# Six discarded weight products ahead of the last transposes in five of a batch's eight runs

### What is the reference?

```python
xn = ln(x, g_norm)                                   # x: (8, 512, 512) f32
q = (xn @ Wq).reshape(b, n, 16, 64).transpose(0, 2, 1, 3)
k, v = split(xn @ Wkv)                               # one head of 64, a null key and value in front
q, k = l2norm(q) * q_scale, l2norm(k) * k_scale
sim = einsum('bhid,bjd->bhij', q, k) * 8.0 + attn_bias
attn = softmax(where(causal, neg, sim), axis=-1)
out = einsum('bhij,bjd->bhid', attn, v)
x = x + ln(out.transpose(0, 2, 1, 3).reshape(b, n, 1024) @ Wout, g_out)
```

### What does the change do?

In runs 1, 2, 3, 5 and 6 of each batch entry TensorE computes six products of the query weights with themselves, 128 rows against 512 columns each, into `ps_o`, after the third filling place and before `pt` 4. Nothing reads them: `pv` starts `ps_o` anew. Ahead of them TensorE waits until the previous pair's result has left `ps_o`.

```diff
 OH_AT, OL_AT = 19, 19
+WARM_RUNS, WARM = (1, 2, 3, 5, 6), 6
 PT_BY_DVE = (1, 2)
...
+            def keep_warm(b, p):
+
+
+                wait(pe, o_drained, at(b, PAIRS, p))
+                for i in range(WARM):
+                    pe.matmul(ps_o[:], wq_hi[:, i % KC, 0:P], wq_hi[:, i % KC, 0:N], start=True, stop=True)
...
                     elif what == "pt" and exists(b):
+                        if i == GROUPS - 1 and p in WARM_RUNS:
+                            keep_warm(b, p)
                         turn_probs(b, p, i)
```

### What does the profiler show before the change?

The page is one execution under the profiler, slowest core; times in us unless marked ns, Lnnn a source line. Parts: engine busy times, 40 slices in busy tenths (PEclk is TensorE's granted clock), DMA queues, the critical chain, the costliest instruction groups (busy, mean ns, idle before and its releaser), DMA issues.

```text
span 1209.9 us, 21419 instructions
## 1 busy us (share of the span) xinstructions
PE 1008.2 (83%) x5472; PEld 677.9 (56%) x5472; DVE 798.8 (66%) x2118; ACT 598.7 (49%) x1657; POOL 646.8 (53%) x1255
## 2 busy tenths in 40 slices
PE   0665879899888979898888978898897979899778
PEld 0342446576565746575465755566565755567446
DVE  7644586856676576765767576766767576776763
ACT  4242565644555255543556255553557255553670
POOL 5222575745575374644556364754657364754760
PEclk9877899999898988899799989899799998999999
DMA  5103222222313232123313132132222223132311
GB/s 178 44 18 88 70 70 53 53 71 86 80 44 80 72 95 53 46 69 96 79 27 93 47 98 51 44 96 79 70 53 57 83 71 78 44 87 70 79 44 53
DMA packets 104369, 83.72 MB, mean 69 GB/s; under 512 B 72248, under 2 KB 72768, under 8 KB 104272
## 3 DMA queue, kind: packets, MB, share of 16 engines
q1 hardware_dynamic: 104272, 82.78, 26.3%
HBM read 57.56 MB, written 8.43 MB: 55 GB/s over the span
## 4 chain that ended last, share of the span: by engine, by line
PE 47%; POOL 16%; issue 15%; DVE 13%; ACT 6%; DMA 2%; DVEq 1%; ACTq 0%; POOLq 0%; SPq 0%
PE ps_g L666 12%; PE ps_o L644 10%; PE ps_g L565 10%; POOL pr L945 8%; PE ps_pt L629 5%; POOL rq L875 4%; PE ps_s L619 3%; DVE qss L1122 2%; PE ps_s L620 2%; DVE pr L1189 2%; PE ps_g L559 2%; ACT pr L832 2%; ACT qsq L799 2%; DVE pts L1232 1%; DVE qf L1132 1%
## 5 line engine op out<-in xcount | busy, mean ns | idle before, releaser
L832 ACT ACTIVATE pr<-pr,mn 128x512 f32<-128x512 f32 (+3 forms) x512 | 283.7, 555 | 280.2 <-DVE mn L1189 279.5
L945 POOL TENSOR_TENSOR pr<-pr,rr 128x128 f32<-128x128 f32 (+3 forms) x512 | 362.8, 739 | 0.0
L1189 DVE CUSTOM_DVE_ANT_0 pr<-ps_s,tb,nsn 128x512 f32<-128x512 f32 (+3 forms) x512 | 266.5, 545 | 106.5 <-PE ps_s L620 99.4
L629 PE MATMUL ps_pt<-ident,pr 128*128 128x128 f32 x1280 | 206.7, 288 | 88.7 <-DVE pts L1232 61.2
L629 PEld LDWEIGHTS ps_pt<-ident,pr 128*128 128x128 f32 x1280 | 153.7, 148 | 119.0 <-issue 73.1
L644 PE MATMUL ps_o<-pts,v 128*64 128x512 f32 (+3 forms) x1024 | 188.3, 509 | 0.0
L619 PE MATMUL ps_s<-ka,qa 128*128 128x512 f16 (+3 forms) x512 | 156.9, 306 | 26.4 <-DVE mn L1189 20.4
L875 POOL TENSOR_TENSOR rq<-qssg,half 128x8 f32<-128x8 f32 x64 | 106.8, 1669 | 127.3 <-DVE qssg L1125 127.3
L855 ACT ACTIVATE pts<-ps_pt 128x512 f32<-128x512 f32 x192 | 112.0, 583 | 119.2 <-PE ps_o L644 117.4
L620 PE MATMUL ps_s<-kb,qb 65*128 65x512 f16 (+3 forms) x512 | 154.9, 304 | 0.0
L644 PEld LDWEIGHTS ps_o<-pts,v 128*64 128x64 f32 x1024 | 72.2, 156 | 100.9 <-issue 95.4
(11 more groups left out here) (143 smaller groups left out, 1499.6 us busy)
## 6 DMA issues: line engine op xcount, KB each, us to landing
tb<-bias_rows SPq DMA_DIRECT2D x64, 512.0 KB, 4.0
xs<-x SPq DMA_DIRECT2D x32, 256.0 KB, 3.9
res<-x SPq DMA_DIRECT2D x32, 256.0 KB, 2.9
out<-res SPq DMA_DIRECT2D x32, 256.0 KB, 2.0
pts<-L_cond_Wq SPq DMA_DIRECT2D x4, 512.0 KB, 5.7
pts<-L_cond_Wout SPq DMA_DIRECT2D x4, 512.0 KB, 3.6
qn<-L_cond_w SPq DMA_DIRECT2D x1, 1024.0 KB, 11.0
qa<-qn SPq DMA_TRANSPOSE x64, 4.5
```

The costliest lines, as they stand in the source:

```text
L629: mm = pe.transpose(ps_pt[n % 2][:, col + (t - kb_) * P:col + (t - kb_ + 1) * P], pr[:, slot(p, h), at_:at_ + P], ident[:])
L832: act.activation(e, e, ACT.Exp, bias=mn[:, s, t:t + 1], scale=-1.0, accum_out=rs[:, s, t:t + 1]).then_inc(exp_done, 1)
L945: m = pool.tensor_tensor(e, e, rr[:, s, t:t + 1].broadcast_to([P, S_N[t]]), ALU.mult)
L1189: dve.tensor_tensor_reduce(pr[:, s, S_AT[t]:S_AT[t] + S_N[t]], ps_s[i % SBANKS][:, 0:S_N[t]], tb[p % 2][:, h, 0:S_N[t]], 1.0, nsn[:, t, 2 ...
```

### How long did it take before?

| | |
|---|---|
| time, median of 3 | 1212.46 us |
| time of the profiled execution | 1211.66 us |
| its span | 1209.9 us |
| mean granted TensorE clock | 0.928 |
| PE busy | 1008.2 us (83%) x5472 |
| DVE busy | 798.8 us (66%) |
| POOL busy | 646.8 us (53%) |
| ACT busy | 598.7 us (49%) |
| chain that ended last | PE 47%, POOL 16%, issue 15%, DVE 13%, ACT 6%, DMA 2% |
| PE waiting in L629 (`pt`) for the copy of L1232 | 61.2 us, 51 times, longest 2.7 us |

### Did it help?

Run time went up by 1.7%.

With the change the kernel takes 1230.03 us (median of 4, 1229.21 to 1231.09) against 1211.49 us before (median of 4): a ratio of 1.0166, 95% interval 1.0143 to 1.0189. That is 18.5 us slower by the medians and 20 us by the ratio.

A forecast was written before the change was run, and what follows sets the result against it. TensorE was taken as the engine nearest to the limit, slowed by a lower clock after pauses. Per entry 1.4 + 1.4 + 0.2 - 1.5 - 0.5 = +1.0 us, seven entries +7 us: 1219 us, range 1203 to 1228.

The forecast's parts named there:

- the main mechanism: Runs 2 and 3: products come after the pause, behind already slow transposes of x, with no wait left to fill; 1.4 us each.
- runs 2 and 3 pay the six products' full 1.4 us each: Runs 2 and 3, on the chain: the clock rises no earlier than before, so each run grows by 1.4 us.
- run 5 saves 1.5 us in an entry and run 1 saves 0.5 us: Products fit the 2.7 us pause and keep the clock up; run 5 counted in full, run 1 partly because TensorE waits later.
- the count of seven alike entries: Whole kernel: the sum of +1.0 us for a batch entry was counted seven times, giving +7 us.
- run 6's products overrun a pause like run 4's by 0.2 us: Run 6: its pause was taken to be like run 4's 1.09 us, so the products add some 0.2 us.
- the last entry gives nothing: Last batch entry: it has no rows of x to turn, so it was left out of the count.
- The strongest way to the other side: Clock also stays up through run 3, run 1 saves in full: entry gains some 2 us, about 1197 us; faster 0.28.

### Why the prediction went the right way and fell short

The prediction said 1219 us, from 1203 to 1228 us, and slower by about 7 us; the kernel took 1230.03 us against 1211.49 us, about 20 us slower by the ratio. The direction held, and so did the main mechanism, that the products of runs 2 and 3 stand on TensorE's path and fill nothing. Three other terms of the sum failed, and together they put the time outside the range: the saving of runs 1 and 5 came to half of what was counted, run 6 grew by 1.2 us in an entry and not by 0.2 us, and the last batch entry, put at nothing, grew by 3.2 us (part of which is in the first two). (A batch entry is one of the eight sequences; it is worked off in eight runs, 0 to 7.)

**The main cause of the loss is where the products stand in runs 2 and 3.** TensorE's pause in run 2 lies ahead of the transposes of x, for VectorE's normalised rows, and the products come only behind those transposes; in run 3 only 0.17 us of pause stands ahead of them. There they fill nothing: their time goes onto TensorE's path. Behind that path wait a load of x and run 3. The six take 2.63 and 2.40 us instead of 1.6 us, as the clock is low for most of them; not all of that is lost, for the value products behind them, slow before the change, got 1.5 and 0.9 us shorter. With products in runs 2 and 3 alone the kernel took 1226.63 us, a ratio of 1.0146 to the kernel before. With the same number of products in all five runs, but those of runs 2 and 3 moved ahead of the transposes of x, it took 1203.96 us, 26 us less than with the change as it is and faster than before (ratio 0.9951); run 2 went from 16.13 to 13.49 us. With none in runs 2 and 3 and those of runs 1, 5 and 6 kept, the ratio was 0.9975.

**Predicted: runs 2 and 3 pay the six products' full 1.4 us each, as the clock rises again at the same time as before.** The size held, within what the runs can tell. The prediction counted seven times 2.8, 19.6 us. Alone the two groups cost 17.7 us (1.0146). Beside the products in runs 1 and 5 they cost 0.0197 of 1210 us, 24 us: the difference between the kernel with products in runs 1 and 5 (ratio 0.994) and that with products in 1, 2, 3 and 5 (1.0137), give or take 6 us by the two intervals. Run by run it was 1.6 us in run 2 (15.13 to 16.77) and 1.5 us in run 3 (13.86 to 15.36); with the products of run 6 in place as well, 1.0 and 1.1 us (16.13 and 14.98). The reason given for it did not hold as it stands: in the entry looked at, the granted clock from the transposes of x to the end of the value products went from 0.55 and 0.60 to 0.73 and 0.76, and this stretch grew by only 0.4 and 0.7 us. The clock did not stay low for as long as before. That the whole still came to about 1.4 us a run is luck in part.

**Predicted: run 5 saves 1.5 us in an entry and run 1 saves 0.5 us.** The clock did as was said: in run 1 the last transposes and value products went from 1.09 and 3.53 us to 0.63 and 2.52 us. With products in these two runs alone an entry in the middle of the kernel lost 1.87 us, against 2.0 us predicted. But the whole saved 7 us (ratio 0.994), half of the 14 us counted. Three steps failed. One is the count of seven alike entries: the last entry grew by 2.0 us instead, and the first two together saved only 1.9 us; their run 1 had a pause of 1.5 to 1.6 us where the later ones had 2.7 us, and no slow work behind it to save. By the one trace that makes 9.3 us; between that and the 7 us of the whole stands the spread of executions. The second is that the slow work behind run 1's pause was read from one entry: of the five middle entries before the change, each with a pause of 2.7 us there, only two had the slow value products (3.5 and 3.4 us), the other three took 2.5 us. The third is that run 5's value products, being on the chain, could be counted in full. Run 5 shrank by 0.5 us on average, from 16.66 to 16.17 us, not by 1.5 us. It is ended by ScalarE's copy of the result, and that came when it did before whenever run 5 had been 16.2 us long: in one entry the value products ended 14.8 us into run 5 with the change and 16.2 us before, and run 5 kept its 16.2 us. Just ahead of the copy ScalarE now stood 1.5 us for a result of GpSimd; before the change it had waited only 0.2 us for TensorE there, so the next path ran 0.2 us behind. Only where run 5 had taken 17.3 us did it shrink, to 16.2 us; the rest of the entry's saving came in runs 2, 3 and 6. That the middle entries came so close to 2.0 us is therefore luck in part.

**Predicted: run 6's products overrun a pause like run 4's by 0.2 us.** This step failed. (A pause of 1.09 us as in run 4 would leave 0.3 us of the 1.4 us; run 6's own was 1.19 us.) Run 6 grew from 13.29 to 14.48 us. With products in run 6 alone the kernel took 1211.46 us, a ratio of 0.9992. But once run 5's value products end sooner, a pause of 1.5 us stands early in run 6 where 0.5 us stood in those entries. In the kernel with the change the clock then fell ahead of the products in each of the five middle entries. The slow work ate the later pause and the products stood on the path. With products in runs 1, 2, 3 and 5 and none in run 6, and with the clock still low there, that run took 13.1 us in four of five entries; with them 14.5 us. In one and the same trace, that of products in runs 1, 5 and 6, run 6 took 13.0 us where the clock stayed up and 14.5 us where it fell. So in run 6 the products' price is 0.2 us (12.8 us without them at full clock) or 1.4 us, by the clock ahead of them. For the kernel as a whole it isn't measured well: 3.5 us by the ratios and 7.3 us by the medians beside runs 1, 2, 3 and 5, 4 us by the ratios beside runs 1 and 5 (0.994 to 0.9975), all with intervals that overlap, against 1.4 us predicted.

**Predicted: the last entry gives nothing.** This step failed too: the entry grew by 3.2 us. From run 3 on it has nothing in its filling places, and runs 3, 5 and 6 had a pause of only 0.17 us ahead of the last transposes. Runs 3 and 6 grew by 1.1 us each; run 5 went from 9.29 to 12.00 us, with the clock low (0.86). Run 2 gave 1.4 us back.

**The sum.** By the ratios the steps are 24 us for runs 2 and 3, less 7 us for 1 and 5, and some 3.5 us for run 6, against 19.6 - 14 + 1.4 = 7 us. They add up to 20 us because each is the difference between two of the kernels on the way to the whole change; the order of the steps decides how much falls to which. The strongest way to the other side, that run 2's products would keep the clock up through run 3, came in part and did not pay: over the five middle entries run 3's granted clock was 0.89 in each with the change, against 0.76 in three and 0.88 in two before, but it took 14.98 us against 14.20 us on average.

### What carries over to other kernels?

Here discarded work to hold TensorE's clock paid inside a pause, ahead of the instruction that waits, and cost its time where no pause was left: look for which instruction of TensorE has the wait in its row, and put the products directly before that one (26 us lay between two places that are four or eight transposes apart). And price each place on the trace as it will be once the other places have changed: with the pause ahead of run 5's last transposes shortened, a longer one stood early in run 6, and the clock was low where the next group stood. Look at the first and the last pass of a loop too, and at how close the next path runs behind the one that is made shorter.

### What did the runs show of the hardware?

That the same pauses lower the clock in one kernel and not in another had not been expected. In run 6 pauses of 1.52 and 0.61 us were followed by transposes of 1.11 us with the change, and pauses of 1.51 and 0.61 us by transposes of 0.66 us with products in runs 1 and 5 alone; in the latter kernel the clock fell in run 6 in one of the five middle entries. The last entry before the change shows runs 3 to 6 with the same length, 9.3 us, at full clock. With the change its run 5 has the pauses of run 4 up to there (0.55 us for VectorE's minimum, 1.01 us for ScalarE's copy), and the clock fell in run 5 and not in run 4. And before the change run 1 had the same pause of 2.7 us in each of the third to the seventh entry, and the value products behind it took 3.5 and 3.4 us in two of them and 2.5 us in the other three. So the pause just ahead on TensorE's timeline does not decide it alone; what else does was not isolated. The kernel before alternated from the third to the sixth entry, run 2 between 15.2 and 16.5 us and run 5 between 17.3 and 16.2 us, while the entry as a whole took 138.2 to 138.7 us; in the seventh both were short, and it took 136.7 us.

The Trainium skill, "TensorE: Matmul & The Clock Gate", section "What's actually happening", states that the gate is set by an activity monitor whose window is free-running and isn't reset by a kernel's start. The two traces of run 6 don't contradict that, but no run here shows the monitor itself or that this is the reason. The same section has two settings of the clock, 1.2 and 2.4 GHz. The trace of the change agrees: one discarded product took 387 ns at the least and 776 ns at the most, a factor of two; groups of four transposes took 0.60 to 0.66 us or 1.05 to 1.11 us, and something between, such as the 0.97 us above, where the clock changed on the way.

A higher granted clock was no measure of success: it was 0.928 before, 0.945 with the change at 1230 us, and 0.946 with products in runs 1 and 5 at 1202 us.
